# A second round of row maxima in the middle of a slot, and two unread matmuls in each of the first 16 slots

## The chip, the cores and the metric

The kernel runs on all 8 NeuronCores of one Trainium2 chip. Each core takes one of the 8 sequences of the batch and runs the same program; the cores don't talk to each other. The metric is the device time of the slowest core in microseconds (us), median of several runs. In the text PE is TensorE (the matmul engine), DVE is VectorE, ACT is ScalarE, POOL is GpSimd, SP issues DMAs.

## The reference, cut to what matters

One transformer layer for x of 8 x 2048 x 1024. The attention has 16 heads whose scores are a product of two low-rank score matrices, and it is followed by a gated feed-forward network with integer weights:

```python
h = _layernorm(x)
q1, k1 = (h @ Wq1.T).reshape(b, n, 16, 4), (h @ Wk1.T).reshape(b, n, 16, 4)
q2, k2 = (h @ Wq2.T).reshape(b, n, 16, 8), (h @ Wk2.T).reshape(b, n, 16, 8)
v = (h @ Wv.T).reshape(b, n, 16, 64)
logits = einsum('bnhr,bmhr->bhnm', q1, k1) * einsum('bnhr,bmhr->bhnm', q2, k2) * SCALE
attn = softmax(where(causal, -inf, logits))
x = x + einsum('bhnm,bmhd->bnhd', attn, v).reshape(b, n, 1024) @ Wo.T + bo
g = _layernorm(x)
x = x + (silu(g @ wg.T) * (g @ wu.T)) @ wd.T        # hidden size 3072
```

The row maximum of the logits, which a softmax subtracts, has to be known before the exponential of a row is taken.

## The kernel before, in words

**Tiling.** A core's 2048 tokens are cut into 4 chunks of 512 query tokens. After a prologue (first layer norm, projections, expansion of q and k to 32 values a head in `Q33` and `K33`, most of the values `VO`) the program runs through four stages c = 0 to 3, one for each chunk, and a tail. In a stage, 8 pairs of heads p are done one after the other, and for a pair the `NK[c]` = 4, 8, 12 or 16 key tiles i of 128 keys. One (c, p, i) is a **slot**; there are 32, 64, 96 and 128 of them, numbered n = 0 to 319 through the program (`SLOT0` = 0, 32, 96, 192). The head pair with its chunk is G = 8c + p.

**What PE does in a slot**, in this order: `scores` of the slot (two matmuls into `S_PS`, one for each head; in the last four key tiles of a pair four small mask matmuls more); one **round** of row maxima (`maxima`, below); `weigh` of the slot before (two matmuls of `Pt` with `VO` into `PV`; where i is 1 it comes behind the fill); and the slot's share of **fill**: units of a generator (`fill_units`) that walks through the matmuls of everything else: `rb` (spreads the inverted softmax sums), `val` (late values), `wo`, `mean` and `sq`, `gate`, `up`, `down` of the chunk before. A unit is one matmul of 512 columns, or nothing ("rest", "apply": units that only pass time). A slot has 10 or 11 units in stage 1 and 7 or 8 in stage 2. In stage 0 it has none in slots 0 to 15, except one unit (an `rb`) in slots 8 and 12, and two (late values) in each of slots 16 to 31, with an `rb` more in every fourth. Between PE and ACT stands the exponential `Pt` of a slot: `scores` of a slot waits for the exponential of the slot before.

**Row maxima.** For a later pair G, `maxima` computes scores with queries as rows into the two banks `A_PS`, and DVE reduces them (`reduce_round`, a reduce of 2 x up to 512 elements a row into `mpart`). That is a round; a pair needs 4 rounds in chunk 0, 8, 12 and 16 in the others, and after a pair's last round DVE forms `mneg`, which SP transposes and copies into a row of `Q33`. There is only one `A_PS`: `maxima` waits for the reduce of the round before (`a_red`), and the reduce waits for `maxima` (`a_mm`). Rounds are handed out evenly: 40 over the 32 slots of stage 0, 72 over the 64 of stage 1, 104 over the 96 of stage 2, one in each of the first 96 slots of stage 3. So every fourth slot of stage 0 (3, 7, ... 31), every eighth of stage 1 (39, 47, ... 95) and every twelfth of stage 2 (107, 119, ... 191) has **two** rounds, 24 slots in all, and each of them is the last key tile of its pair.

**Fill and its banks.** A group of fill matmuls writes one of two PSUM banks `F_PS`, by turns; `f_free` says that a bank has been read. `gate` banks are read by DVE (`actg`, after ACT's `th`), `wo` and `down` by DVE (`resid`), `up` by ACT (`cen`). Which group DVE reads in which slot is fixed ahead by `done_in`; `section_vec` does it, for `gate` with a lag of 3 units (`late=3`).

In the engine programs the order of a slot is

```python
# PE
scores(c, p, i, n); maxima(*rounds[0], na, A_PS)
if i != 1 and n > 0: weigh(n - 1)
for _ in range(share(c, s + 1) - share(c, s)): next(fill)
if i == 1: weigh(n - 1)
for r in rounds[1:]: maxima(*r, na, A_PS)
# DVE
reduce_round(*rounds[0], na, A_PS)
if n in INVERT: invert_sums(INVERT[n])
for key in done_in(c, n - SLOT0[c], late=3): section_vec(key)
for r in rounds[1:]: reduce_round(*r, na, A_PS)
```

## Time and profile before

| | us |
|---|---|
| median of 3 runs | 1218.07 (1215.96 to 1219.17) |
| the profiled execution | 1220.91 |
| its span, slowest core (7) | 1219.3 |
| spans of the other cores | 1209.2 to 1216.3 |
| PE busy | 1089.5 (89%) |
| DVE busy | 636.7 (52%) |
| ACT busy | 553.4 (45%) |

The span runs from the first to the last instruction of a core; 1.6 us of the execution's own time lie around it. All rows below are of core 7. On it stage 0 begins at 173.6 us, stage 1 at 246.8, stage 2 at 471.2, stage 3 at 750.7 (the start of the exponential of its first slot), and the last exponential starts at 1037.1. PEclk is the granted clock of TensorE as a share of 2.4 GHz: 1.00 is 2.4 GHz and 0.50 is 1.2 GHz; a stretch with a value between has had both.

### The profile page before, as it was taken

Reading aid. Unit: us, or ns where it says so; the run is one execution under the profiler, and the core shown is the slowest. Engines: PE = TensorE matmul, PEld = TensorE weight load, DVE = VectorE, ACT = ScalarE, POOL = GpSimd, SP = SyncE. Lnnn points to the kernel's source line nnn. Section 1 sums busy time; section 2 is a strip of 40 time slices with the busy share of each in tenths; the row PEclk is TensorE's granted clock in tenths of the full one; section 3 lists DMA queues with packets and bytes.
Section 4 is the critical chain, followed back from the end, with each engine's and each line's share of the span. In section 5 each row is a group of like instructions: output and inputs, shape, how many; then the busy total and the mean of one; then the engine's idle time right before and its main releaser. Section 6 shows DMA issues by size and latency. Waiting matters only on the chain.

```text
span 1219.3 us, 20236 instructions; the slowest of 8 cores (1209.2 to 1219.3 us)
## 1 busy us (share of the span) xinstructions
PE 1089.5 (89%) x6240; PEld 440.6 (36%) x6240; DVE 636.7 (52%) x821; ACT 553.4 (45%) x732; POOL 433.0 (36%) x567
## 2 busy tenths in 40 slices
PE   2888878788989999989999999999999999989998
PEld 0333334333333333333333333333333333434443
DVE  1455566777545545765555555776666611441111
ACT  2355644444544433544555443565566565223310
POOL 1234500014445432243444442132333331266651
PEclk9799985977999999989999999999999999999999
DMA  8520241132788788845666885532222253454444
GB/s 221 113 70 1 33 86 31 31 61 48 109 128 124 130 129 157 187 97 118 136 134 128 187 192 127 105 87 89 71 89 71 79 156 113 130 143 144 145 152 125
DMA packets 70918, 136.51 MB, mean 112 GB/s; under 512 B 23264, under 2 KB 23392, under 8 KB 70560
## 3 DMA queue, kind: packets, MB, share of 16 engines
q0 software_dynamic: 41232, 107.77, 42.4%
q1 hardware_dynamic: 29584, 27.45, 7.9%
q8 instruction: 56, 0.92, 0.3%
q14 instruction: 46, 0.38, 0.1%
HBM read 142.32 MB, written 29.36 MB: 141 GB/s over the span
## 4 chain that ended last, share of the span: by engine, by line
PE 73%; DVE 11%; issue 6%; ACT 4%; DMA 3%; POOL 1%; SPq 0%; DVEq 0%; ACTq 0%; POOLq 0%
PE ps L812 26%; PE ps L824 11%; PE ps L749 10%; PE ps L730 6%; DVE mpart L1005 5%; PE ps L682 5%; PE ps L790 4%; PE ps L666 2%; PE ps L633 2%; DMA xf<-xT 1%; ACT Pt L924 1%; PE ps L696 1%; PE ps L801 1%; DVE xn L996 1%; DMA resid<-xT 1%
## 5 line engine op out<-in xcount | busy, mean ns | idle before, releaser
L1005 DVE TENSOR_REDUCE mpart<-ps 128x2 f32<-128x1024 f32 (+2 forms) x320 | 340.7, 1065 | 230.8 <-PE ps L682 143.3
L924 ACT ACTIVATE Pt<-ps 128x1024 bf16<-128x1024 f32 (+1 forms) x320 | 286.6, 896 | 293.0 <-PE ps L730 176.1
L812 PE MATMUL ps<-xn,ring 128*128 128x512 bf16 x1536 | 369.4, 380 | 23.9 <-DVE actg L1094 16.4
L812 PEld LDWEIGHTS ps<-xn,ring 128*128 128x128 bf16 x1536 | 146.5, 98 | 211.2 <-issue 52.2
L594 POOL DMA_DIRECT2D ring<-wscr x187 | 103.2, 552 | 300.3 <-PE ps L812 133.2
L824 PE MATMUL ps<-h,ring 128*128 128x512 bf16 x768 | 183.7, 386 | 2.0 <-DVE resid L1098 1.6
L749 PE MATMUL ps<-Pt,VO 128*128 128x512 bf16 (+3 forms) x640 | 181.4, 367 | 0.0
L682 PE MATMUL ps<-K,Q 33*128 33x512 bf16 (+3 forms) x640 | 118.6, 364 | 46.1 <-DVE mpart L1005 45.2
L1094 DVE SCALAR_TENSOR_TENSOR actg<-th,ps 128x512 f32<-128x512 f32 x96 | 65.8, 686 | 126.6 <-ACT th L962 126.3
L730 PE MATMUL ps<-Q,K 33*128 33x512 bf16 (+3 forms) x640 | 119.5, 369 | 9.7 <-ACT Pt L924 7.8
L563 POOL TENSOR_TENSOR h<-actg,cen 128x512 bf16<-128x512 f32 x96 | 122.7, 1278 | 2.9 <-ACT cen L959 1.3
L824 PEld LDWEIGHTS ps<-h,ring 128*128 128x128 bf16 x768 | 74.9, 99 | 92.3 <-issue 10.4
L959 ACT ACTIVATE cen<-ps 128x512 f32<-128x512 f32 x96 | 57.4, 598 | 75.5 <-PE ps L812 75.3
L962 ACT ACTIVATE th<-ps 128x512 f32<-128x512 f32 x96 | 57.4, 598 | 71.3 <-PE ps L812 71.0
L730 PEld LDWEIGHTS ps<-Q,K 33*128 33x128 bf16 x640 | 31.8, 94 | 139.5 <-issue 139.2
L596 POOL DMA_DIRECT2D ring<-wgT x40 | 23.0, 574 | 153.1 <-PE ps L790 113.3
L749 PEld LDWEIGHTS ps<-Pt,VO 128*128 128x128 bf16 x640 | 39.5, 99 | 72.3 <-issue 60.9
L790 PE MATMUL ps<-attn,ring 128*128 128x512 bf16 x256 | 64.9, 400 | 0.4 <-issue 0.2
L1098 DVE TENSOR_TENSOR resid<-resid,ps 128x512 f32<-128x512 f32 x32 | 21.9, 685 | 79.6 <-PE ps L824 79.6
L696 PE MATMUL ps<-maskrhs_sb,masklhs_sb 64*128 64x64 bf16 x1024 | 61.3, 199 | 0.0
L682 PEld LDWEIGHTS ps<-K,Q 33*128 33x128 bf16 x640 | 34.4, 95 | 74.5 <-issue 74.0
L666 PE MATMUL ps<-wv,xn 128*128 128x512 bf16 x224 | 58.8, 379 | 0.0
(77 smaller groups left out, 875.5 us busy)
## 6 DMA issues: line engine op xcount, KB each, us to landing
ring<-wscr POOLq DMA_DIRECT2D x187, 256.0 KB, 3.2
wscr<-ring POOLq DMA_DIRECT2D x80, 256.0 KB, 5.1
ring<-wgT POOLq DMA_DIRECT2D x40, 256.0 KB, 4.9
ring<-wuT POOLq DMA_DIRECT2D x40, 256.0 KB, 5.0
ring<-wdT POOLq DMA_DIRECT2D x40, 256.0 KB, 5.0
xf<-xT SPq DMA_DIRECT2D x8, 1024.0 KB, 11.1
resid<-xT SPq DMA_DIRECT2D x32, 256.0 KB, 7.9
out<-resid SPq DMA_DIRECT2D x32, 256.0 KB, 4.1
```

Source lines behind the costliest of these rows:

```text
L563: e.tensor_mul(h[m], act_g[m % 2], cen[m % 2]).then_inc(h_mul, 1)
L594: e.dma_start(out=ring[slot], in_=wscr[k // 2][:, k % 2, :]).then_inc(ld_ring[slot], 16)
L666: mm = e.matmul(bank(2 + u % 2), xn[c % 2][:, k * 512 + t * 128:k * 512 + (t + 1) * 128], wv_sb[half][:, k * 512:(k + 1) * 512], start=(k ...
L682: mm = e.matmul(to[:, hh * 512:hh * 512 + wd], Q33[c][p][p0:p0 + 33, qt * 128:(qt + 1) * 128], K33[p][p0:p0 + 33, rd * 512:rd * 512 + wd], ...
L696: mm = e.matmul(to[:, c0:c0 + 64], masklhs_sb[r, m0:m0 + 128], maskrhs_sb[r, kind * 64:kind * 64 + 64], start=False, stop=(half == 1))
L730: mm = e.matmul(S_PS[:, hh * 512 + off:(hh + 1) * 512], K33[p][p0:p0 + 33, i * 128:(i + 1) * 128], Q33[c][p][p0:p0 + 33, off:512], start=T ...
L749: mm = e.matmul(PV[:, hh * 512 + off:(hh + 1) * 512], VO[:, v0:v0 + 128], Pt[n % 2][:, hh * 512 + off:(hh + 1) * 512], start=(i == 0), sto ...
L790: mm = e.matmul(fb, ring[t % RING][:, k * 128:(k + 1) * 128], attn[k], start=(k == 0), stop=(k == 7))
L812: mm = e.matmul(fb, ring[t % RING][:, k * 128:(k + 1) * 128], xn2[k], start=(k == 0), stop=(k == 7))
L824: mm = e.matmul(fb, ring[t % RING][:, k * 128:(k + 1) * 128], h[8 * j + k], start=(j == 0 and k == 0), stop=(j == 2 and k == 7))
L924: e.activation(Pt[n % 2].rearrange("p (a t) -> p a t", a=2)[:, :, off:512], S_PS.rearrange("p (a t) -> p a t", a=2)[:, :, off:512], AF.Exp ...
L1005: e.reduce_max(mpart[G % 2].rearrange("p (a x) -> p a x", a=2)[:, :, qt * 4 + rd:qt * 4 + rd + 1], frm.rearrange("p (a t) -> p a t", a=2)[ ...
```

## The change

Three things are changed. On PE the second round's `maxima` moves from behind a slot's fill to its middle: half the units (rounded down), then the second round, then the rest; `weigh` of an i = 1 slot comes last. On DVE the second `reduce_round` moves ahead of the slot's `section_vec`. And stage 0 gets two units of fill in slots 0 to 15 too: "warm", two matmuls of 128 x 512 of `avg_sb` with `xn[1]` into a fill bank that nobody reads. They wait for `f_free` only from slot 12 on.

```diff
 for _n in range(NS[0]):
-    SHARE0.append(SHARE0[-1] + (1 if _n >= 8 and _n % 4 == 0 else 0) + (2 if _n >= NS[0] - 4 * len(V_LATER) else 0))
+    SHARE0.append(SHARE0[-1] + (1 if _n >= 8 and _n % 4 == 0 else 0) + 2)
 def section0():
-    s = [("rb", 0, m, 4, 1) for m in range(6)]
-    for k, (c, u) in enumerate(reversed(V_LATER)):
-        s.insert(6 - k, ("val", c, u, 8, 8))
+    s = []
+    for n in range(NS[0]):
+        if n >= 8 and n % 4 == 0:
+            s.append(("rb", 0, n // 4 - 2, 4, 1))
+        if n < NS[0] - 4 * len(V_LATER):
+            s.append(("warm", 0, n, 0, 2))
+        elif n % 4 == 0:
+            c, u = V_LATER[n // 4 - (8 - len(V_LATER))]
+            s.append(("val", c, u, 8, 8))
     return s
...
+                        if kind == "warm":
+
+                            k = BANK_NO["rb", 0, 0 if m < 8 else m // 4 - 1]
+                            if k >= 2:
+                                e.wait_ge(f_free[k % 2], k // 2)
+                            for j in range(2):
+                                e.matmul(F_PS[k % 2], avg_sb, xn[1][:, j * 512:(j + 1) * 512], start=True, stop=True)
+                                yield
+                            continue
...
-                        for _ in range(share(c, s + 1) - share(c, s)):
+                        units = share(c, s + 1) - share(c, s)
+                        for _ in range(units // 2):
+                            next(fill)
+
+                        for r in rounds[1:]:
+                            maxima(*r, na, A_PS)
+                            na += 1
+                        for _ in range(units - units // 2):
                             next(fill)
                         if i == 1:
                             weigh(n - 1)
-                        for r in rounds[1:]:
-                            maxima(*r, na, A_PS)
-                            na += 1
...
-                        for key in done_in(c, n - SLOT0[c], late=3):
-                            section_vec(key)
                         for r in rounds[1:]:
                             reduce_round(*r, na, A_PS)
                             na += 1
+                        for key in done_in(c, n - SLOT0[c], late=3):
+                            section_vec(key)
```

What stands on the engines now is shown at three places. In the changed file the lines have other numbers: `maxima` is L682 before and L688 now, `scores` L730 and L736, `weigh` L749 and L755, the masks L696 and L702, `gate` and `up` L812 and L827, the warm matmuls L775.

PE, stage 0, from the `weigh` of slot 2 to that of slot 4, before (slot 3 has the last round of pair 2 ahead of this and the first of pair 3 here; `xn_189` is `xn[1]`):

```order
L749 MATMUL ps<-Pt_111,VO 128x256 x2
L682 MATMUL ps<-K_3_46,Q_0_3_54 128x128 x2
L696 MATMUL ps<-maskrhs_sb,masklhs_sb 128x64 x4
L730 MATMUL ps<-Q_0_1_52,K_1_44 128x512 x2
L696 MATMUL ps<-maskrhs_sb,masklhs_sb 128x64 x4
L682 MATMUL ps<-K_3_46,Q_0_3_54 128x256 x2
L696 MATMUL ps<-maskrhs_sb,masklhs_sb 128x64 x4
L749 MATMUL ps<-Pt_112,VO 128x128 x2
```

and of the change:

```order
L755 MATMUL ps<-Pt_111,VO 128x256 x2
L775 MATMUL ps<-xn_189,avg_sb 128x512
L688 MATMUL ps<-K_3_46,Q_0_3_54 128x128 x2
L702 MATMUL ps<-maskrhs_sb,masklhs_sb 128x64 x4
L775 MATMUL ps<-xn_189,avg_sb 128x512
L736 MATMUL ps<-Q_0_1_52,K_1_44 128x512 x2
L702 MATMUL ps<-maskrhs_sb,masklhs_sb 128x64 x4
L688 MATMUL ps<-K_3_46,Q_0_3_54 128x256 x2
L702 MATMUL ps<-maskrhs_sb,masklhs_sb 128x64 x4
L755 MATMUL ps<-Pt_112,VO 128x128 x2
L775 MATMUL ps<-xn_189,avg_sb 128x512 x2
```

One unread matmul stands on each side of the second round in slot 3, and two behind the `weigh` of slot 4.

PE, stage 2, from the `weigh` in slot 143 to the first round of slot 144, before (pair G = 22; the `ring` tiles are weights):

```order
L749 MATMUL ps<-Pt_111,VO 128x256 x2
L812 MATMUL ps<-xn_7_136,ring_88 128x512
L812 MATMUL ps<-xn_0_129,ring_89 128x512
L812 MATMUL ps<-xn_1_130,ring_89 128x512
L812 MATMUL ps<-xn_2_131,ring_89 128x512
L812 MATMUL ps<-xn_3_132,ring_89 128x512
L812 MATMUL ps<-xn_4_133,ring_89 128x512
L812 MATMUL ps<-xn_5_134,ring_89 128x512
L812 MATMUL ps<-xn_6_135,ring_89 128x512
L682 MATMUL ps<-K_6_49,Q_2_6_73 128x512 x2
L730 MATMUL ps<-Q_2_4_71,K_4_47 128x512 x2
L682 MATMUL ps<-K_6_49,Q_2_6_73 128x512 x2
```

and of the change:

```order
L755 MATMUL ps<-Pt_111,VO 128x256 x2
L827 MATMUL ps<-xn_7_136,ring_88 128x512
L827 MATMUL ps<-xn_0_129,ring_89 128x512
L827 MATMUL ps<-xn_1_130,ring_89 128x512
L827 MATMUL ps<-xn_2_131,ring_89 128x512
L688 MATMUL ps<-K_6_49,Q_2_6_73 128x512 x2
L827 MATMUL ps<-xn_3_132,ring_89 128x512
L827 MATMUL ps<-xn_4_133,ring_89 128x512
L827 MATMUL ps<-xn_5_134,ring_89 128x512
L827 MATMUL ps<-xn_6_135,ring_89 128x512
L736 MATMUL ps<-Q_2_4_71,K_4_47 128x512 x2
L688 MATMUL ps<-K_6_49,Q_2_6_73 128x512 x2
```

The second round moved up by four matmuls; between it and the next round stand now four matmuls and `scores`, where `scores` alone stood.

DVE, stage 1, slots 69 to 72, before (each `mpart` row is the reduce of a round, `actg` reads a `gate` bank; slot 71 has the second reduce of the first `mpart` row, the `actg_164` of gate 13 and the first reduce of the next `mpart` row):

```order
L1094 SCALAR_TENSOR_TENSOR actg_163<-th_161,ps 128x512
L1005 TENSOR_REDUCE mpart_202<-ps 128x2 x2
L1094 SCALAR_TENSOR_TENSOR actg_164<-th_162,ps 128x512
L1005 TENSOR_REDUCE mpart_202<-ps 128x2 x2
L1094 SCALAR_TENSOR_TENSOR actg_163<-th_161,ps 128x512
```

and of the change (reduce is L1024, `actg` L1113):

```order
L1113 SCALAR_TENSOR_TENSOR actg_163<-th_161,ps 128x512
L1024 TENSOR_REDUCE mpart_202<-ps 128x2 x3
L1113 SCALAR_TENSOR_TENSOR actg_164<-th_162,ps 128x512
L1024 TENSOR_REDUCE mpart_202<-ps 128x2
L1113 SCALAR_TENSOR_TENSOR actg_163<-th_161,ps 128x512
```

The second reduce of slot 71 now stands ahead of the reading of gate 13's bank.

## Rows read from the trace of the kernel before

**Rows 1.** Busy time by stretch: length, then PE, PEld, DVE, ACT, POOL, PEclk, DMA.

```profile
173.50:208.00 34.50, 27.99 (x254) 13.26 (x248) 20.83 (x34) 14.24 (x19) 0.00 (x0) 0.54 0.15 36
208.00:247.00 39.00, 29.52 (x260) 14.25 (x260) 27.62 (x40) 18.00 (x25) 0.00 (x0) 0.88 0.13 31
247.00:471.00 224.00, 204.52 (x1252) 83.88 (x1252) 126.06 (x167) 99.20 (x133) 90.54 (x122) 0.94 0.70 109
471.00:751.00 280.00, 255.37 (x1538) 100.33 (x1536) 167.72 (x203) 132.95 (x167) 111.94 (x162) 0.97 0.71 147
```

**Rows 2.** Waits of PE (us, times, longest) in 173:247, 247:471, 471:751.

```profile
PE ps L682 <- DVE mpart L1005: 13.2, 19, 1.5
...
PE ps L682 <- DVE mpart L1005: 10.6, 11, 1.8
...
PE ps L682 <- DVE mpart L1005: 13.8, 12, 1.9
```

**Rows 3.** Timeline, slots 55 and 56 (stage 1): start, length, engine, line, operation.

```profile
319.86 0.22 PE L682 MATMUL ps<-K,Q 33*128 33x128 bf16 x2
...
320.30 2.32 PE L812 MATMUL ps<-xn,ring 128*128 128x512 bf16 x10
...
322.56 0.39 PE L682 MATMUL ps<-K,Q 33*128 33x512 bf16 x2
...
322.78 0.38 PE L730 MATMUL ps<-Q,K 33*128 33x512 bf16 x2
323.06 1.23 DVE L1005 TENSOR_REDUCE mpart<-ps 128x2 f32<-128x1024 f32 x1 [2.38 <-PE ps L682]
...
324.43 0.29 PE L682 MATMUL ps<-K,Q 33*128 33x256 bf16 x2 [1.27 <-DVE mpart L1005]
```

**Rows 4.** Timeline, slots 155 and 156 (stage 2), PE.

```profile
645.64 0.38 PE L682 MATMUL ps<-K,Q 33*128 33x512 bf16 x2
...
646.18 1.67 PE L812 MATMUL ps<-xn,ring 128*128 128x512 bf16 x7
647.79 0.39 PE L682 MATMUL ps<-K,Q 33*128 33x512 bf16 x2
...
649.66 0.29 PE L682 MATMUL ps<-K,Q 33*128 33x256 bf16 x2 [1.27 <-DVE mpart L1005]
```

**Rows 5.** Timeline, slots 71 and 72 (stage 1).

```profile
379.67 2.78 PE L812 MATMUL ps<-xn,ring 128*128 128x512 bf16 x11
...
380.91 0.69 DVE L1094 SCALAR_TENSOR_TENSOR actg<-th,ps 128x512 f32<-128x512 f32 x1 [0.60 <-ACT th L962]
...
382.38 0.39 PE L682 MATMUL ps<-K,Q 33*128 33x512 bf16 x2
```

**Rows 6.** Timeline, the slots behind 107 (stage 2) and in 47 and 48 (stage 1).

```profile
507.13 0.61 PE L682 MATMUL ps<-K,Q 33*128 33x512 bf16 x2 [1.87 <-DVE mpart L1005]
...
294.92 1.50 DVE L1089 TENSOR_TENSOR xn<-cen,rstd 128x512 bf16<-128x512 f32 x2
295.15 0.29 PE L682 MATMUL ps<-K,Q 33*128 33x128 bf16 x2 [1.02 <-DVE mpart L1005]
...
296.34 0.41 DVE L1005 TENSOR_REDUCE mpart<-ps 128x2 f32<-128x256 f32 x1
```

**Rows 7.** Timeline, stage 0: a full round at 1.2 GHz and one at 2.4 GHz.

```profile
206.69 0.61 PE L682 MATMUL ps<-K,Q 33*128 33x512 bf16 x2 [0.67 <-DVE mpart L1005]
...
207.51 1.23 DVE L1005 TENSOR_REDUCE mpart<-ps 128x2 f32<-128x1024 f32 x1
...
215.57 0.39 PE L682 MATMUL ps<-K,Q 33*128 33x512 bf16 x2
...
216.13 1.23 DVE L1005 TENSOR_REDUCE mpart<-ps 128x2 f32<-128x1024 f32 x1 [0.70 <-PE ps L696]
```

**Rows 8.** Busy time of two stretches around slot 16, columns as in Rows 1.

```profile
200.00:210.00 10.00, 8.17 (x72) 4.32 (x70) 7.15 (x12) 4.09 (x6) 0.00 (x0) 0.50 0.16 32
210.00:220.00 10.00, 7.61 (x68) 3.44 (x66) 6.12 (x9) 4.20 (x6) 0.00 (x0) 0.82 0.15 30
```

More of the change, by code:

```diff
@@ L1062, in section_vec @@
                 kind, c, m = key
-                if kind in ("rest", "rstd", "up", "val"):
+                if kind in ("rest", "rstd", "warm", "up", "val"):
                     return
```

## The prediction

> **What bounds the kernel now.** The view of busy time by stretch comes first. PE is busy for 91% of stages 1 and 2 (204.52 of 224, 255.37 of 280) at a clock near 1.00, so there a wait of PE that goes away shortens the span by nearly its length. Stage 0 is another thing: slots 0 to 15 take 34.5 us at a mean clock of 0.54, slots 16 to 31 take 39 us at 0.88, and PE is idle for 6.5 and 9.5 us of them [rows 1]. The view of waits says for what PE stands still: `maxima` waiting for DVE's reduce, 13.2 us in stage 0, 10.6 in stage 1, 13.8 in stage 2 [rows 2]. The timeline shows where. In slot 55 the second round starts at 322.56, `scores` of the next slot at 322.78, and then PE has nothing it may do until the reduce (323.06, 1.23 us long) is over: the next round starts at 324.43 with 1.27 us of idle time before it [rows 3]. The same stands behind slot 155 in stage 2 [rows 4]. So the bound of a slot with two rounds is PE's fill and then one whole round, one after the other.
>
> I call a **loop** the time from the start of one `maxima` to the earliest start of the next: 324.43 - 322.56 = 1.87 us for a round of 1024 elements [rows 3]; the same 1.87 at 647.79 to 649.66 [rows 4]. With a shorter reduce it is shorter: estimated 1.33 us for 512 elements (a reduce of 0.69 as the `actg` of the same size takes, by rows 5) and 1.07 for 256 (0.41 to 0.43, rows 6).
>
> **Second round in the middle, stages 1 and 2.** From the first `maxima` to the first fill matmul 0.54 us pass in slot 155 (0.44 in slot 55, whose round is short); a fill matmul takes (322.56 - 320.30) / 10, near 0.22 us [rows 3, 4]. With u units, half of them h, and loops A and B of the two rounds, the time from the slot's first round to the next slot's first round is
>
> before: 0.5 + 0.22 u + B; after: max(A, 0.5 + 0.22 h) + max(B, 0.22 + 0.22 (u - h) + 0.22), the last two terms being the round itself and `scores`.
>
> Check of the first: slot 55 gives 2.70 + 1.87 = 4.57, and the trace 324.43 - 319.86 = 4.57 [rows 3]; slot 155 gives 3.91, the trace 649.66 - 645.64 = 4.02 [rows 4]. The widths come from `a_rounds`. Then, in us:
> - Slot 55 (256 and 1024 elements, 10 units): 4.57 to 1.60 + 1.87 = 3.47, saves 1.1. Slot 95 (both 1024, 11 units): 4.79 to 3.74, saves 1.05. Slots 63 and 79 (1024, then 512): 4.25 and 4.03 to 3.63 and 3.41, save 0.6 each. Slot 87 (1024, then 256): saves 0.35.
> - Slot 39 (both 1024, 11 units) saves 1.05 by the same sum and some 0.35 more, since today DVE adds `resid` of wo 3 ahead of the second reduce. Slot 107 in stage 2 is of that kind: 1.87 us are waited behind it against the usual 1.27 [rows 6]; 7 units give 0.2 by the sum, and with the 0.6 it saves 0.8.
> - Slot 143 (256, then 1024, 8 units): 4.13 to 3.25, saves 0.9. Slots 155, 167, 179 (both 1024, 7 units) keep two loops, 3.74, against 3.9 to 4.0: 0.25 each. Slot 191: 0.4. Slot 131 (1024, then 256): loses 0.1. Slot 119, with `resid` and `xn` on DVE: I take 0.4.
>
> **What the new order on DVE costs.** `section_vec` now stands behind the second reduce. PE needs a gate's bank again 8 units after the gate's last matmul. Only three of the 16 slots have a gate there; in slots 63 and 143 the bank is wanted in the next slot. In slot 71 it is wanted at unit 9 of 11: `actg` ended at 380.91 + 0.69 = 381.60, when PE came to unit 9 (379.67 + 9 x 0.22) [rows 5]. After the change the second round starts near 380.8, its reduce ends 1.73 us later (0.50 + 1.23), `actg` 0.8 us behind that, so PE stands at unit 9 for some 1.4 us: slot 71 saves 0.1 instead of 1.5. In slot 47 there is no fill (an "apply" stretch), and DVE does two `xn` (294.92, 1.50 us) ahead of the second reduce at 296.34, whose matmuls started at 295.15 [rows 6]. The reduce gets earlier by about 0.6 us, the `xn` and with them POOL's `cen` of the next pair later by about 1.3. I take a loss of 0.5 us, as `gate` 0 comes soon behind; its ends are 0 and 1.3. No DMA is moved past anything on SP or POOL; SP's transposes wait for `mneg`, which slots 39, 95, 107 and 191 deliver earlier or at the same time.
>
> Stage 1: 1.4 - 0.5 + 1.1 + 0.6 + 0.1 + 0.6 + 0.35 + 1.05 = 4.7. Stage 2: 0.8 + 0.4 - 0.1 + 0.9 + 0.75 + 0.4 = 3.15. Together 7.9 us.
>
> **The unread matmuls, stage 0.** 32 matmuls cost 0.22 us each at 2.4 GHz, 6.9 us, and twice that, 13.7 us, at 1.2 GHz. Slots 16 to 31 show what such fill does to the clock, since they carry two matmuls a slot already: it was 0.50 to the end of slot 15 and 0.82 in the ten microseconds in which they begin, and 0.88 over slots 16 to 31 [rows 1, 8]. I take the clock of slots 0 to 15 to rise from 0.54 to 0.85 or more. What that gives: from `maxima` to the start of the reduce 0.82 us pass at 1.2 GHz (206.69 to 207.51) and 0.56 at 2.4 GHz (215.57 to 216.13) for the widest round [rows 7]; over the four widths I take 0.19 us a round. The 20 rounds of slots 0 to 15 would give 3.8 us if the loop alone set the pace. It doesn't everywhere: in the first slot of each pair the exponential of 1024 elements does, and DVE has the `attn` products of slots 8 and 12. And the matmuls have to fit: at 2.4 GHz a round's loop of some 1.5 us holds `maxima`, `weigh`, two unread matmuls and `scores`, 0.2 + 0.3 + 0.45 + 0.2 = 1.15 us, so they are covered by the reduce; if DVE's reduce were not the cover they would cost their 6.9 us. I take 2 us saved, between 0 and 4. The second round's place changes nothing in stage 0: with one matmul ahead instead of two PE waits for the first reduce either way.
>
> **Sum.** 7.9 + 2 = 10 us, from the profiled execution's 1220.9 to 1210.9. That execution lies 2.8 us above the median of the runs, so the forecast is 1218.1 - 10 = **1208**.
>
> **A rule against it.** In slots 0 to 15 the granted clock was 0.54 while PE worked in short groups with waits between, 27.99 of 34.5 us [rows 1]. The Trainium skill ("TensorE: Matmul & The Clock Gate", section "A second HAM failure mode: psum-queue depth-cycling") says that where PE idles briefly between groups of matmuls the clock swings between the two levels and the throughput is that of a re-warmed engine again and again. By this rule the new fill, with a wait for the reduce in every loop, would leave the clock swinging, and stage 0 would save half of what I take or nothing, which is the second rival. The trace of slots 16 to 31 agrees with it in kind: 0.88, not 1.00.
>
> **The rivals.**
> - The forecast: the waits behind the double slots shrink as summed, and the clock rises. 60%. Own range 1205 to 1212.
> - The clock keeps swinging or stays low for part of slots 0 to 15, and the unread matmuls eat what it gives; only the 7.9 us or less come: 1210 to 1214, say 1212. For it: 0.54 now, with PE busy for 27.99 of 34.5 us [rows 1]. Against it: 0.82 as soon as the late values began [rows 8]. 16%.
> - The new waits on DVE take most of the gain in stages 1 and 2: `wo`, `down` and `xn` late by a reduce in slots 39, 47, 107 and 119 as gate 13 is in slot 71, four more times 1.4 us = 5.6. Then 1208 + 5.6, near 1214, or 1216 with stage 0 at nothing. For it: `section_vec` really is a whole reduce later. Against it: those banks are wanted 8 units later or more. 9%.
> - More than summed: the clock stays at 1.00 from slot 0 through 31 (another 2 us each half), and PE's shorter idle times spare one or two drops in stages 1 and 2 (0.94 and 0.97 [rows 1]): 1201. 9%.
> - Slower: the clock stays at 1.2 GHz through slots 0 to 15, and the unread matmuls, which stand behind `weigh` and ahead of `scores`, are exposed. They cost 13.7 us, less what lies in idle time: 6.5 us at most [rows 1], nothing if they push `scores` and so the exponential. From +7.2 to +13.7, against the 7.9 saved: 1217 to 1224. It decides (slower than before) once more than 7.9 of 13.7, 58%, is exposed. Against it: PE then has no idle time left, and slots 16 and 17 were just such slots when the clock rose. 6%.
>
> **How the numbers follow.** 0.3% is 3.7 us, about what a measurement of this kernel can tell from no change: below 1214.4 is faster, above 1221.7 slower. Faster: the forecast, the case of 1201, the clock rival and a third of the DVE rival, less the tails: 0.84. Slower: 0.03, the worse half of the last. Same: 0.13. The range reaches from 1202 to 1215: it leaves out the last rival and tails of the DVE one and of 1201, under 2 in 10, and takes in 0 and 4 us for stage 0 and both ends of slot 47.
>
> **What would show it.** PEclk of slots 0 to 15 at 0.8 or more, and the stretch 1 to 3 us shorter. PE's wait for `mpart` down from 10.6 to about 5 in stage 1, and from 13.8 to about 9 in stage 2, now split between the second round and the next (0.3 behind slot 55's). A wait of about 1.4 us of a `gate` matmul for `actg` in slot 71 that wasn't there. Stage 3 and the tail unchanged, within 1 us. I am wrong if the clock of slots 0 to 15 stays near 0.5, or if waits for `resid`, `xn` or `actg` grow by more than 3 us in stages 1 and 2.

## The result and the profile after

The changed kernel takes 1211.03 us (median of 6 runs, 1207.51 to 1212.87) against 1217.18 for the kernel before in the same comparison: ratio 0.9953, 95% interval 0.9939 to 0.9967, so 0.47% faster, some 6 us where 10 were forecast. A second comparison on another chip (e9 below) gave 0.9949 (0.9935 to 0.9963). Some executions of every kernel here are some per cent longer, with the cores of one die or of both at a lower granted clock; the ratios and intervals leave these out, the medians in us hold them. The profiled execution is 1212.28 us against 1220.91. Its slowest core is now core 1. The page begins so:

```profile
span 1210.5 us, 20304 instructions; the slowest of 8 cores (1197.3 to 1210.5 us)
...
PE 1090.2 (90%) x6272; PEld 439.9 (36%) x6272; DVE 636.8 (53%) x821; ACT 549.8 (45%) x732; POOL 433.0 (36%) x567
```

What matters stands in the first line: the cores have drifted apart, 13 us from fastest to slowest against 10 before. The kernel before was itself wide in its profiled execution: in the comparison of e9 the cores lie 5.5 us apart on average before, and 9.8 us with the change. There the mean of the 8 cores fell by 8.7 us (1210.99 to 1202.28) and the slowest core by 7.1 (1214.1 to 1207.0). The metric sees the slowest.

To see where the time went I cut each core's span at the starts of the exponentials of slots 0, 16, 32, 96, 192 and 319 and took the median over the 8 cores (worked out from the traces, us). e3 is the changed kernel with one group of DMAs issued earlier, and e9 is the changed kernel once more:

| | slots 0-15 | 16-31 | stage 1 | stage 2 | stage 3 | tail |
|---|---|---|---|---|---|---|
| before | 34.5 | 38.9 | 223.9 | 276.7 (275.8 to 280.0) | 286.6 | 180.9 |
| changed | 31.3 | 39.3 | 220.0 | 275.8 (272.0 to 280.2) | 283.8 | 181.2 |
| changed, e9 | 32.6 | 38.8 | 220.7 | 277.1 (272.3 to 279.7) | 283.8 | 181.3 |
| e3 | 31.3 | 39.3 | 220.0 | 273.7 (272.6 to 276.0) | 283.8 | 182.2 |

So slots 0 to 15 won 3.2 us, stage 1 3.9, stage 3 2.8 (none forecast), and stage 2 won 0.9 in the median and nothing on the cores that set the time. In e9 these are 2.0, 3.2, 2.8 and a loss of 0.4. Stage 0 as a whole fell from 73.3 us to 71.1 in both. Busy time by stretch on core 1, which answers to [rows 1]; the columns are length, PE, PEld, DVE, ACT, POOL, PEclk, DMA:

```profile
171.70:203.00 31.30, 25.33 (x283) 12.86 (x280) 20.80 (x34) 14.02 (x19) 0.00 (x0) 1.00 0.16 40
203.00:243.00 40.00, 32.05 (x260) 14.96 (x260) 27.63 (x40) 17.25 (x24) 0.00 (x0) 0.83 0.12 31
243.00:464.40 221.40, 204.49 (x1254) 83.19 (x1254) 127.66 (x169) 98.21 (x134) 90.48 (x122) 0.95 0.68 110
```

On core 1 the clock of slots 0 to 15 is 1.00 (it was 0.54 on core 7). Not every core has that: five are at 1.00 and take 31.3 us, two at 0.95 (32.6 and 32.8 us) and one at 0.90 (33.7); before, all were at 0.52 to 0.57. Slots 16 to 31, where nothing was added, are at 0.82 to 0.95 over the cores (median 0.87) against 0.84 to 0.88 before (0.85). PE's waits in the windows 171:243, 243:464 and 464:745 on core 1, which answer to [rows 2] (us in total, times, longest):

```profile
PE ps L688 <- DVE mpart L1024: 12.0, 18, 1.1
...
PE ps L827 <- DVE actg L1113: 6.6, 8, 1.4
PE ps L688 <- DVE mpart L1024: 5.7, 8, 1.0
...
PE ps L688 <- DVE mpart L1024: 8.3, 17, 1.5
```

The waits for `mpart` came out at 5.7 and 8.3, where 5 and 9 were forecast; PE's wait for `actg` in stage 1 is 6.6 us against 4.9 before. In the last window two waits are new: DVE stands 4.8 us for a DMA and PE 2.8 us for DVE behind it; their rows come below. How a double slot looks now is shown by slot 55, which answers to [rows 3] (PE, core 1):

```profile
314.59 0.22 PE L688 MATMUL ps<-K,Q 33*128 33x128 bf16 x2
...
315.04 1.24 PE L827 MATMUL ps<-xn,ring 128*128 128x512 bf16 x5
316.21 0.39 PE L688 MATMUL ps<-K,Q 33*128 33x512 bf16 x2
316.53 1.25 PE L827 MATMUL ps<-xn,ring 128*128 128x512 bf16 x5
...
318.08 0.28 PE L688 MATMUL ps<-K,Q 33*128 33x256 bf16 x2
```

The second round has five fill matmuls on either side, and the next slot's round carries no idle time any more. 318.08 - 314.59 = 3.49 us, forecast 3.47, before 4.57.

**Double slots one by one.** From the start of a double slot's exponential to that two slots on; median over the 8 cores, before and changed, in us:

| slots | before | changed | won | forecast |
|---|---|---|---|---|
| 39, 40 | 7.31 | 6.59 | 0.7 | 1.4 |
| 47, 48 | 6.35 | 5.57 | 0.8 | -0.5 |
| 55, 56 | 7.67 | 6.59 | 1.1 | 1.1 |
| 63, 64 | 7.56 | 7.01 | 0.55 | 0.6 |
| 71, 72 | 8.01 | 7.91 | 0.1 | 0.1 |
| 79, 80 | 8.01 | 8.00 | 0 | 0.6 |
| 87, 88 | 6.86 | 6.58 | 0.3 | 0.35 |
| 95, 96 | 9.07 | 6.14 | 2.9 | 1.05 |
| 107, 108 | 8.85 | 7.26 | 1.6 | 0.8 |
| 119, 120 | 7.93 | 9.09 | -1.2 | 0.4 |
| 131, 132 | 6.23 | 6.38 | -0.15 | -0.1 |
| 143, 144 | 6.42 | 5.59 | 0.8 | 0.9 |
| 155, 167, 179 | 6.26, 6.04, 6.20 | 6.01, 5.75, 5.91 | 0.8 | 0.75 |
| 191, 192 | 6.64 | 5.92 | 0.7 | 0.4 |

The model of the two loops hits 55, 63, 71, 87, 131, 143, 155, 167 and 179 to 0.1 us. Slots 39 and 40 differ from core to core before: 7.3 us on seven cores and 9.0 on core 7. Much of what the model misses is one thing, the granted clock behind a wait, which slots 95 and 96 show. Before (PE, core 1 of that trace):

```profile
463.45 2.54 PE L824 MATMUL ps<-h,ring 128*128 128x512 bf16 x11
...
468.06 0.39 PE L682 MATMUL ps<-K,Q 33*128 33x512 bf16 x2 [1.48 <-DVE mpart L1005]
...
468.57 3.19 PE L824 MATMUL ps<-h,ring 128*128 128x512 bf16 x7
```

The same slot before on core 2:

```profile
465.82 0.39 PE L682 MATMUL ps<-K,Q 33*128 33x512 bf16 x2 [1.48 <-DVE mpart L1005]
...
466.27 1.67 PE L824 MATMUL ps<-h,ring 128*128 128x512 bf16 x7
```

And after (PE, core 1):

```profile
464.11 0.38 PE L688 MATMUL ps<-K,Q 33*128 33x512 bf16 x2
...
464.55 1.67 PE L839 MATMUL ps<-h,ring 128*128 128x512 bf16 x7
```

Before, on core 1, eleven fill matmuls took 2.54 us (2.4 GHz), and behind a wait of 1.48 us the next seven took 3.19 (1.2 GHz); without the wait the same seven take 1.67. But on core 2 the same wait of 1.48 us was followed by seven in 1.67 us: there the clock didn't fall. Six cores took 9.07 us for the two slots and two (2 and 6) took 7.44, so of the 2.9 us won some 1.3 are the wait and 1.6 the clock behind it, and the second part came on six cores of eight. Slots 197 and 198 in stage 3 show the same from the other side. Before (PE, core 0) and after (PE, core 1):

```profile
760.93 0.42 PE L682 MATMUL ps<-K,Q 33*128 33x512 bf16 x2 [1.02 <-DVE mpart L1005]
...
762.11 2.68 PE L790 MATMUL ps<-attn,ring 128*128 128x512 bf16 x6
```

```profile
758.38 0.39 PE L688 MATMUL ps<-K,Q 33*128 33x512 bf16 x2 [1.02 <-DVE mpart L1024]
...
759.15 1.46 PE L805 MATMUL ps<-attn,ring 128*128 128x512 bf16 x6
```

The wait of 1.02 us is in both, and the one of 0.57 us ahead of it too; only the clock behind them differs. The two slots take 6.92 us on six cores before and on three after (6.87 to 6.95), and 5.28 on the others. What decides whether the clock falls behind a given wait, no run here shows. From slot 200 to 319 both kernels take 264.78 us, the same to the hundredth.

In the other direction, the clock falls in slot 119 or 120 on seven of the eight cores with the change, and did so on two before. The pair takes 7.9 us before where the clock holds and 9.8 where it falls, and with the change 7.5 and 8.6 to 9.6; so at a clock that holds it won the 0.4 that was forecast, and with the falls the median lost 1.2. And slots 79 and 80 won nothing because another wait stood behind: PE's wait for `actg` in slot 80 grew from 0.62 to 1.10 us.

**What the change gave back in stage 2.** Slots 97 to 105 went from 23.9 to 27.7 us (median over cores). SP and DVE of core 1 in the changed kernel (SPq rows are DMA issues):

```profile
465.41 1.14 SPq L472 DMA_TRANSPOSE mrow<-mneg  x1
...
473.17 0.68 SPq L478 DMA_DIRECT2D Q<-mrow  x1
...
474.63 6.37 SPq L465 DMA_DIRECT2D resid<-xT  x8
...
483.30 0.75 DVE L1096 SCALAR_TENSOR_TENSOR resid<-ps,bo_sb,resid 128x512 f32<-128x512 f32 x1 [4.83 <-DMA resid<-xT]
...
484.36 0.59 PE L805 MATMUL ps<-attn,ring 128*128 128x512 bf16 x2 [2.81 <-DVE resid L1096]
...
487.63 3.19 PE L805 MATMUL ps<-attn,ring 128*128 128x512 bf16 x7
```

and before, core 1 of that trace:

```profile
468.41 1.20 SPq L466 DMA_TRANSPOSE mrow<-mneg  x1
...
475.89 5.40 SPq L459 DMA_DIRECT2D resid<-xT  x8
...
483.52 0.75 DVE L1077 SCALAR_TENSOR_TENSOR resid<-ps,bo_sb,resid 128x512 f32<-128x512 f32 x1 [0.31 <-PE ps L790]
```

The transpose now starts 3.0 us earlier, but the eight loads of `resid` only 1.3 us earlier: in SP's order they stand behind the two `Q` rows, and these wait for the transpose to land. That took 7.8 us here (465.41 to 473.17) and 6.0 before (the first `Q` row went out at 474.43), and the difference is what is missing between 3.0 and 1.3; why it landed later no run shows. Before, DVE came to the first `resid` when PE had it ready (0.31 us of idle time); now it stands 4.83 us for the load, PE 2.81 for DVE, and a later seven matmuls take 3.19 us. Core 1 ends 280.2 us of stage 2 with that wait at 4.8 us, core 3 279.7 with 4.4; cores 2, 4 and 6, which show no wait for this load, take 272.0 to 272.8. In the kernel before only cores 2, 6 and 7 had it (0.9, 4.0 and 1.2 us), and core 6 has the longest stage 2 there, 280.0. The chain that ended last in the changed kernel runs through it:

```profile
474.63 8.57 DMA resid<-xT
```

### The profile page after: what moved, and what is told of

It is laid out like the page before. It is cut to its first block, busy times and chain, and to the rows that moved or that the text cites. A ratio compares the mean times of both kernels' runs of the same rounds, so it can differ in the third digit from the quotient of the medians.

```text
span 1210.5 us, 20304 instructions; the slowest of 8 cores (1197.3 to 1210.5 us)
## 1 busy us (share of the span) xinstructions
PE 1090.2 (90%) x6272; PEld 439.9 (36%) x6272; DVE 636.8 (53%) x821; ACT 549.8 (45%) x732; POOL 433.0 (36%) x567
## 4 chain that ended last, share of the span: by engine, by line
PE 73%; DVE 12%; issue 7%; ACT 4%; DMA 2%; POOL 1%; DVEq 0%; SPq 0%; ACTq 0%; POOLq 0%
PE ps L827 26%; PE ps L839 11%; PE ps L755 10%; PE ps L736 7%; DVE mpart L1024 5%; PE ps L688 5%; PE ps L805 4%; PE ps L672 2%; PE ps L639 2%; DMA xf<-xT 1%; ACT Pt L943 1%; PE ps L816 1%; PE ps L702 1%; DVE xn L1015 1%; DVE actg L1113 1%
## 5 line engine op out<-in xcount | busy, mean ns | idle before, releaser
L1024 DVE TENSOR_REDUCE mpart<-ps 128x2 f32<-128x1024 f32 (+2 forms) x320 | 340.5, 1064 | 221.4 <-PE ps L688 136.2
L827 PE MATMUL ps<-xn,ring 128*128 128x512 bf16 x1536 | 370.8, 381 | 25.7 <-DVE actg L1113 18.3
L827 PEld LDWEIGHTS ps<-xn,ring 128*128 128x128 bf16 x1536 | 145.7, 98 | 212.5 <-issue 55.3
L839 PE MATMUL ps<-h,ring 128*128 128x512 bf16 x768 | 182.2, 382 | 2.0 <-DVE resid L1117 1.7
L755 PE MATMUL ps<-Pt,VO 128*128 128x512 bf16 (+3 forms) x640 | 178.7, 362 | 0.0
L688 PE MATMUL ps<-K,Q 33*128 33x512 bf16 (+3 forms) x640 | 116.2, 356 | 33.8 <-DVE mpart L1024 32.2
L1113 DVE SCALAR_TENSOR_TENSOR actg<-th,ps 128x512 f32<-128x512 f32 x96 | 65.8, 685 | 123.4 <-ACT th L981 123.1
L736 PE MATMUL ps<-Q,K 33*128 33x512 bf16 (+3 forms) x640 | 117.7, 364 | 9.3 <-ACT Pt L943 7.2
L736 PEld LDWEIGHTS ps<-Q,K 33*128 33x128 bf16 x640 | 31.4, 93 | 145.7 <-issue 145.7
L755 PEld LDWEIGHTS ps<-Pt,VO 128*128 128x128 bf16 x640 | 39.6, 99 | 73.1 <-issue 61.5
L702 PE MATMUL ps<-maskrhs_sb,masklhs_sb 64*128 64x64 bf16 x1024 | 58.7, 193 | 0.0
L688 PEld LDWEIGHTS ps<-K,Q 33*128 33x128 bf16 x640 | 34.4, 95 | 58.8 <-issue 58.4
```

The lines of the kernel that those rows point to most:

```text
L688: mm = e.matmul(to[:, hh * 512:hh * 512 + wd], Q33[c][p][p0:p0 + 33, qt * 128:(qt + 1) * 128], K33[p][p0:p0 + 33, rd * 512:rd * 512 + wd], ...
L736: mm = e.matmul(S_PS[:, hh * 512 + off:(hh + 1) * 512], K33[p][p0:p0 + 33, i * 128:(i + 1) * 128], Q33[c][p][p0:p0 + 33, off:512], start=T ...
L755: mm = e.matmul(PV[:, hh * 512 + off:(hh + 1) * 512], VO[:, v0:v0 + 128], Pt[n % 2][:, hh * 512 + off:(hh + 1) * 512], start=(i == 0), sto ...
L827: mm = e.matmul(fb, ring[t % RING][:, k * 128:(k + 1) * 128], xn2[k], start=(k == 0), stop=(k == 7))
L839: mm = e.matmul(fb, ring[t % RING][:, k * 128:(k + 1) * 128], h[8 * j + k], start=(j == 0 and k == 0), stop=(j == 2 and k == 7))
L1024: e.reduce_max(mpart[G % 2].rearrange("p (a x) -> p a x", a=2)[:, :, qt * 4 + rd:qt * 4 + rd + 1], frm.rearrange("p (a t) -> p a t", a=2)[ ...
```

## The experiments

e1 to e4 ran on one chip, e5 to e8 on a second and e9 to e11 on a third, each beside the kernel before; ratios are to that.

**e1, the unread matmuls alone.** The kernel before with `SHARE0`, `section0` and the "warm" units of the change, order of the rounds as before.

```diff
-    SHARE0.append(SHARE0[-1] + (1 if _n >= 8 and _n % 4 == 0 else 0) + (2 if _n >= NS[0] - 4 * len(V_LATER) else 0))
+    SHARE0.append(SHARE0[-1] + (1 if _n >= 8 and _n % 4 == 0 else 0) + 2)
```

> Only the two unread matmuls in slots 0 to 15; the second round stands behind the fill and DVE's order is as before. If the parts are independent: slots 0 to 15 take 31.3 us as in the changed kernel (34.5 before) at a clock of 1.00, slots 16 to 31 within 1 us of before, stages 1 and 2 as before but for what the DMA of resid gives back; 2 to 3 us less than before in all, 1214 to 1215. If the saving in slots 0 to 15 comes from the new place of the second round instead, the clock rises and the stretch stays at 33 us or more.

Measured: 1212.38 us, ratio 0.9982 (0.9972 to 0.9991), which is 2.2 us. Slots 0 to 15 take 30.7 us and stage 0 as a whole 70.0 (73.3 before); the other stages are within 0.4 us of before. The mean of the cores fell by 3.2 us, the slowest core by 2.9 on average. This part is worth 2 to 3 us, as expected, and it does not need the other.

**e2, the order alone.** The kernel before with the second round in the middle on PE and ahead of `section_vec` on DVE, no unread matmuls.

```diff
-                        for _ in range(share(c, s + 1) - share(c, s)):
+                        units = share(c, s + 1) - share(c, s)
+                        for _ in range(units // 2):
                             next(fill)
```

> Only the two orders (PE's second round in the middle, DVE's second reduce ahead of section_vec); no unread matmuls. If the parts are independent: slots 0 to 15 take 34 to 34.5 us at a clock near 0.54, stage 1 is shorter by 2.5 to 4 us, and in stage 2 slots 95 to 97 and 107 to 108 win about 5 us of which the wait for the resid load takes back 3 to 5 on most cores; 3 to 4 us less than before in all, 1213 to 1214. The rival, that the warm clock is a condition for the gain of the order, gives 0 to 1 us here.

Measured: 1211.90 us, 0.9983 (0.9973 to 0.9992). That is 2.1 us, where 3 to 4 were expected. Stage 1 falls to 221.2 and stage 3 to 283.9, but stage 2 stays at 277.1 (273.3 to 280.3), and all 8 cores show DVE's wait for the `resid` load, 2.8 to 4.1 us. Here the new wait eats the gain of stage 2 in the median. The clock of slots 0 to 15 is 0.51 to 0.57, so the order needs no warm clock there to win in stages 1 and 3.

**e3, the wait taken away.** The changed kernel, but SP issues the eight `resid` loads of stage 2 ahead of `max_rows(G + 1)`, whose `Q` rows wait for the transpose. The loads keep their own wait (for the exponential of slot 96).

```diff
+                    if c == 2 and p == 0:
+                        e.wait_ge(s_exp, SLOT0[2])
+                        for m in range(8):
+                            load_resid(1, m)
                     if nxt:
                         max_rows(G + 1)
...
-                    if c == 2 and p == 0:
-                        e.wait_ge(s_exp, SLOT0[2])
-                        for m in range(8):
-                            load_resid(1, m)
```

> The changed kernel, and SP issues the eight resid loads of chunk 1 (stage 2) ahead of the copy of the row of maxima of pair 17 instead of behind it, so that they don't wait for the transpose to land. DMA theory (the time saved up to slot 100 is waited again for that load, 3.2 to 4.8 us on cores 0, 1, 3 and 7): the wait of DVE for the load goes to 0 on all cores, slots 100 to 104 take about 15 us instead of 20 on core 1, stage 2 is 272 to 273 us on every core instead of 272 to 280, and the kernel takes 1206 to 1208. Rival (the missing gain lies in DVE's new order, the load only shows what waits anyway): the wait goes but slots 100 to 110 keep their length, 1210 to 1212.

Measured: 1204.94 us, 0.9925 (0.9912 to 0.9938). SP and DVE, core 1:

```profile
460.47 1.16 SPq L472 DMA_TRANSPOSE mrow<-mneg  x1
...
463.93 6.87 SPq L465 DMA_DIRECT2D resid<-xT  x8
...
474.01 0.75 DVE L1096 SCALAR_TENSOR_TENSOR resid<-ps,bo_sb,resid 128x512 f32<-128x512 f32 x1 [0.47 <-PE ps L805]
```

The loads start 3.5 us behind the transpose instead of 9.2, and the first `resid` waits for PE again. No core waits for the load; stage 2 falls to 273.7 (272.6 to 276.0), where 272 to 273 was expected on every core. What is left is a second DMA that the change exposed. In slot 100 DVE stands for `dcol`, the softmax sums that SP turns to columns, and PE stands for DVE (core 1; the row that stands alone is the same work on core 1 of the kernel before, without a wait):

```profile
469.00 0.20 DVE L1072 RECIPROCAL dinv<-dcol 128x8 f32<-128x8 f32 x1 [0.78 <-DMA dcol<-un]
...
469.95 0.60 PE L794 MATMUL ps<-ident_sb,dexp 128*128 128x128 bf16 x4 [0.65 <-DVE dexp L1076]
```

```profile
479.67 0.60 PE L779 MATMUL ps<-ident_sb,dexp 128*128 128x128 bf16 x4
```

All 8 cores of e3 have it, 0.7 to 2.1 us on DVE, and all 8 of the changed kernel, 0.2 to 1.4; no core of the kernel before has. Slot 100 takes 4.79 us in e3 and 2.84 before, and slots 97 to 105 take 25.9 against 23.9. No run took this wait away.

**e4, the same edit without the change.** The kernel before with SP's eight loads moved as in e3.

```diff
+                    if c == 2 and p == 0:
+                        e.wait_ge(s_exp, SLOT0[2])
+                        for m in range(8):
+                            load_resid(1, m)
                     if nxt:
                         max_rows(G + 1)
```

> The kernel before with the same earlier resid loads. DMA theory: before, only two cores waited for the load (4.0 and 1.2 us on cores 6 and 7 of the profiled execution), so the kernel gains 1 to 3 us, less than the changed kernel does. If the load matters in both alike: the same gain in both. Slot 101 to 104 stay at 11.5 us on cores that didn't wait.

Measured: 1214.57 us, 1.0003 (0.9993 to 1.0012), where a gain of 1 to 3 us was expected. No core waits for the load here. None does in e1 either, which has the loads and the order of the rounds where they stood; so the waits of 0.9, 4.0 and 1.2 us on cores 2, 6 and 7 of the profiled execution of the kernel before were not there in a second one. Moving the loads is worth nothing to the kernel before and about 0.25% to the changed one (by ratios taken on different chips): the wait was exposed by the change itself.

**e5, DVE in the old order.** e3, but with `section_vec` ahead of the second reduce again.

```diff
+                        for key in done_in(c, n - SLOT0[c], late=3):
+                            section_vec(key)
                         for r in rounds[1:]:
                             reduce_round(*r, na, A_PS)
                             na += 1
-                        for key in done_in(c, n - SLOT0[c], late=3):
-                            section_vec(key)
```

> The kernel of e3 (changed, with the earlier resid loads), but on DVE the second reduce stands behind section_vec again as before; PE keeps the second round in the middle. If DVE's new order costs what the prediction said: slots 71 and 72 get shorter by 1.2 to 1.4 us (no wait of a gate matmul for actg there), slots 39, 40, 107 and 108 longer by 0.3 to 1 us each pair since resid is added ahead of the reduce; in all within 1.5 us of e3, 1204 to 1206. If the missing part of the gain in stages 1 and 2 were DVE's order, it would be 3 us or more faster than e3, 1202 or less.

Measured: 1213.12 us, 0.9987 (0.9978 to 0.9997), against 0.9937 for e6 on the same chip and 0.9925 for e3; 1204 to 1206 us was expected, or less. Against e3, slots 71 and 72 win 1.27 us (7.91 to 6.64), as the cost of the stall said. But 39 and 40 lose 1.8, 63 and 64 1.1, 95 and 96 1.9, 119 and 120 2.2, 191 and 192 2.8 (most of it in slot 192, which is why stage 3 is back at 286.7); 107 and 108, and 143 and 144, lose 0.4 each. Slots 39 and 40 on core 5:

```profile
262.60 0.39 PE L688 MATMUL ps<-K,Q 33*128 33x512 bf16 x2 [0.83 <-DVE mpart L1024]
...
263.93 0.75 DVE L1096 SCALAR_TENSOR_TENSOR resid<-ps,bo_sb,resid 128x512 f32<-128x512 f32 x1 [1.12 <-PE ps L805]
...
265.12 1.22 DVE L1024 TENSOR_REDUCE mpart<-ps 128x2 f32<-128x1024 f32 x1
...
266.49 0.23 PE L688 MATMUL ps<-K,Q 33*128 33x128 bf16 x2 [1.77 <-DVE mpart L1024]
...
266.83 4.20 PE L805 MATMUL ps<-attn,ring 128*128 128x512 bf16 x11
```

The second round's matmuls end at 262.60 + 0.39, near 263.0; the reduce starts at 265.12, since DVE waits for a `wo` bank and adds `resid` first. PE then stands 1.77 us, and eleven matmuls take 4.20 us, most of them at 1.2 GHz. On two other cores the clock falls there too (10.1 us for the two slots); on the other five it does not, and the loss is the 1.8 us of the wait alone.

**e6, stage 0 without the middle.** e3, but in stage 0 the second round stands behind the fill as before.

```diff
-                        for _ in range(units // 2):
+                        first = units // 2 if c > 0 else units
+                        for _ in range(first):
                             next(fill)
```

> The kernel of e3, but in stage 0 the second round stands behind the fill again (in stages 1 and 2 in the middle). If the middle costs time in stage 0, as slots 0 to 15 of e1 (30.7 us) against the changed kernel (31.3) say: slots 0 to 15 take 30.7 us, slots 19, 23, 27 and 31 get shorter by some 0.4 us, of which the slots behind them give back a part; 0.5 to 1.5 us less than e3 in all. If those 0.6 us came from the clock's phase: no difference.

Measured: 1207.47 us, 0.9937 (0.9925 to 0.995), against e3's 0.9925. Slots 0 to 15 take 32.0 us (30.7 to 32.3) against 31.3 in e3, but 32.6 in e5 and e8, which ran on the same chip with the round in the middle. Stage 0 as a whole takes 70.3 us here and 70.0 in e1, the two with the round last, and 70.7 to 71.7 in e3, e5, e8 and e9. That hints at a cost of up to 1 us of the middle in stage 0; with cores of one execution 2 us apart it stays open.

**e7, one unread matmul instead of two.** e3 with one "warm" unit in each of slots 0 to 15.

```diff
-            s.append(("warm", 0, n, 0, 2))
+            s.append(("warm", 0, n, 0, 1))
```

> The kernel of e3 with one unread matmul in each of slots 0 to 15 instead of two. If it is the clock that gives the saving in stage 0 and one matmul is too little to hold it: the clock of slots 0 to 15 falls to 0.5 to 0.8 and they take 32.5 to 34.5 us, 1 to 3 us more than e3. If the clock holds at 1.00: the same 31.3 us or up to 0.5 us less, as the matmuls themselves are hidden behind the reduce.

Measured: 1207.90 us, 0.9953 (0.994 to 0.9966). Slots 0 to 15 take 34.8 us in the median, as long as with none, and 37.4 and 37.9 us on cores 0 and 3, where the clock is 0.57 and 0.53. Busy time from 167 to 203 us on core 1, first e7, then the changed kernel:

```profile
167.00:203.00 36.00, 28.87 (x281) 13.89 (x278) 21.54 (x35) 14.97 (x20) 0.00 (x0) 0.76 0.13 35
```

```profile
167.00:203.00 36.00, 28.31 (x303) 13.90 (x300) 23.25 (x38) 16.44 (x23) 0.00 (x0) 1.00 0.14 35
```

With two, PE does 22 matmuls more in the window and is busy for less time. The clock is 1.00 with two and 0.76 with one on this core, and 0.76 is worth nothing here.

**e8, unread matmuls in stage 1.** e3 with an unread matmul in every third unit of the "rest" and "apply" stretches, in which PE has no fill, in stage 1's slots.

```diff
+                        idle = kind in ("rest", "apply") and c == 0
...
+                            if idle and j % 3 == 0:
+                                e.matmul(F_PS[k % 2], avg_sb, K33[7][:, 0:512], start=True, stop=True)
                             yield
```

> The kernel of e3, and in stage 1 every third unit of the empty stretches (rest and apply, slots 32 to 36 and 44 to 51) issues an unread matmul of 512 columns, some 37 in all. If those stretches lose time to the clock (0.71 over 242 to 256 us and 0.77 over 285 to 306 us on core 1 of e3): the clock there rises to 0.9 or more and slots 32 to 52 get shorter by 1 to 3 us. If the reduces set their pace: the clock rises and the stretches keep their length or grow by up to 2 us.

Measured: 1207.11 us, 0.9936 (0.9923 to 0.9949). Busy time of the stretch 244 to 465 us on core 3, e8 and then e3:

```profile
244.00:465.00 221.00, 206.86 (x1302) 85.63 (x1299) 126.90 (x166) 98.64 (x134) 92.15 (x125) 1.00 0.70 115
```

```profile
244.00:465.00 221.00, 205.56 (x1266) 83.74 (x1266) 128.52 (x169) 99.50 (x135) 91.73 (x125) 0.95 0.73 113
```

The clock of stage 1 rises to 0.99 to 1.00, and the stage takes 222.2 us against 220.0. DVE's and ACT's work in the same window is a little less, so they are behind, not ahead. Of the 2.2 us, 1.7 are in slot 32 (3.09 to 4.81 us), where the unread matmuls stand ahead of `scores` and are not covered by any wait: from `rb` to `scores` 2.8 us pass (240.20 to 243.00) and 1.0 in e3 (242.99 to 243.98). PE, core 3, where L850 is the unread matmuls:

```profile
240.97 2.10 PE L850 MATMUL ps<-K,avg_sb 128*128 128x512 bf16 x5
243.00 0.39 PE L736 MATMUL ps<-Q,K 33*128 33x512 bf16 x2
```

So what a higher clock gives has to be set against the time of the matmuls that buy it.

**e9, the changed kernel again**, unedited, on the chip of e10 and e11.

> The changed kernel once more, beside the two below on one chip, so that the effect of the earlier resid loads can be read on the same chip. 0.995 of before (0.9939 to 0.9967 on the first chip); if the chip of e3 was merely a better one for the change, this one is at 0.992 to 0.993 too.

Measured: 1209.63 us, 0.9949 (0.9935 to 0.9963). The first result repeats.

**e10, slot 71 repaired.** e3, with `section_vec` ahead of the second reduce in slot 71 alone.

```diff
+                        late_keys = done_in(c, n - SLOT0[c], late=3)
+                        if n == 71:
+                            for key in late_keys:
+                                section_vec(key)
```

> The kernel of e3, and in slot 71 alone DVE reads gate 13's bank ahead of the second reduce. If the stall there is what the prediction said (1.4 us of a gate matmul waiting for actg): slots 71 and 72 are 1.3 us shorter in sum and nothing else changes, 0.1% faster than e3, near 0.9915 of before. If the time is given back within stage 1 by the waits for actg that follow: the same time as e3.

Measured: 1206.13 us, 0.9917 (0.9903 to 0.993). The timeline of slot 71 on core 1, first of the changed kernel:

```profile
374.26 1.04 PE L827 MATMUL ps<-xn,ring 128*128 128x512 bf16 x4
374.44 1.23 DVE L1024 TENSOR_REDUCE mpart<-ps 128x2 f32<-128x1024 f32 x1 [1.03 <-PE ps L688]
...
375.58 0.68 DVE L1113 SCALAR_TENSOR_TENSOR actg<-th,ps 128x512 f32<-128x512 f32 x1
...
376.51 0.59 PE L827 MATMUL ps<-xn,ring 128*128 128x512 bf16 x2 [1.21 <-DVE actg L1113]
```

and of e10:

```profile
369.12 0.69 DVE L1113 SCALAR_TENSOR_TENSOR actg<-th,ps 128x512 f32<-128x512 f32 x1 [0.60 <-ACT th L981]
...
369.37 1.47 PE L827 MATMUL ps<-xn,ring 128*128 128x512 bf16 x6
369.73 1.22 DVE L1024 TENSOR_REDUCE mpart<-ps 128x2 f32<-128x1024 f32 x1
```

The six matmuls of the second half run through without the 1.21 us between them, the pair of slots takes 6.64 us instead of 7.91, and the reduce is covered all the same. Stage 1 is 218.8 us. Against e9 on the same chip (0.9949) this is e3's repair and the slot together; against e3 (0.9925) the slot's part is within the noise of the ratios, and it is the trace that shows it.

**e11, a third matmul in slots 16 to 31.** e3 with one more unread matmul in slots 17 to 19, 21 to 23, 25 to 27 and 29 to 31. The expectation speaks of the kernel of e10, but the kernel that ran leaves out e10's edit for slot 71: its trace has 7.91 us for slots 71 and 72, as e3's, and 220.2 us for stage 1.

```diff
+                        if c == 0 and s >= 16 and i > 0:
+                            k = BANK_NO["rb", 0, s // 4 - 2]
+                            if i == 1:
+                                e.wait_ge(f_free[k % 2], k // 2 + 1)
+                            e.matmul(F_PS[k % 2], avg_sb, xn[1][:, 0:512], start=True, stop=True)
```

> The kernel of e10, and a third matmul (unread, 512 columns) in slots 17 to 19, 21 to 23, 25 to 27 and 29 to 31, where the clock still falls (0.84 over 203 to 242 us on core 1 of e3). If the clock is what those slots lose: it rises to 0.95 or more and slots 16 to 31 take 37 to 38 us instead of 39.2. If the reduces and attn products of DVE set the pace: the clock rises and the stretch stays at 39 us or grows by up to 1 us.

Measured: 1205.09 us, 0.9900 (0.9882 to 0.9919). Slots 16 to 31 take 39.1 us (37.4 to 39.35) against 39.3 in e3 and 38.8 in e10, and their clock is 0.91 to 0.95 against 0.82 to 0.91 in e3 and 0.83 to 0.95 in e10. So the clock rose a little, short of the 0.95 that was expected, and the time did not follow; e10 and e11 can't be told apart in all (0.9917 and 0.9900). They are the fastest versions, 0.8 to 1.0% under the kernel before, and no run has both of their edits.

## Why the forecast of 1208 came near, and which of its steps failed

**The step that failed** is the one sentence on DMAs: "No DMA is moved past anything on SP or POOL", with "SP's transposes wait for `mneg`" taken as the whole of the matter. Nothing was moved in SP's order, and that was the trouble. PE and DVE came 3 us earlier to stage 2, the loads of `resid` only 1.3, because in SP's order they hang behind the landing of a transpose, which itself took 1.8 us longer. A load that had been hidden by the slowness of others became the wait. By e3 against the changed kernel (0.9925 against 0.9949 and 0.9953) it costs about 3 us, some 0.0026 of 1215; e4 shows that it cost nothing before. My own condition ("wrong if waits for `resid` grow by more than 3 us") was met on cores 0, 1 and 3 (3.2, 4.8 and 4.4 us from nothing). It is the main part of the gap between the 10 us forecast and the 6 measured: with it gone, e3 is 9 us under the kernel before. A second transfer, `dcol`, became a wait in the same slots and is still there in e3.

That 1208 came near is in part luck. Stage 3 won 2.8 us where nothing was summed, and the pairs of slots 95 and 107 won twice their terms or more; this stood against the waits for the two transfers and against slots 79 and 119.

**Stage 0, unread matmuls**: forecast 2 us, 0 to 4. Measured over stage 0 as a whole 2.2 us in the changed kernel, twice, and, as a part by itself, 0.18% or 2.2 us (e1). Mechanism and size were right. Inside it the clock of slots 0 to 15 rose further than the 0.85 taken, to 0.90 to 1.00, and the stretch won 3.2 us (2.0 in e9). The step "The second round's place changes nothing in stage 0" is not borne out and not refuted (e6). The rule I had set against it, the Trainium skill's "TensorE: Matmul & The Clock Gate", section "A second HAM failure mode: psum-queue depth-cycling", has a clock that swings where PE idles briefly between groups. Slots 0 to 15 of the changed kernel do not bear it out on five of the eight cores: 1.00, with PE idle for 6 of 31.3 us on core 1. The three other cores (0.90 and 0.95), slots 16 to 31 (0.82 to 0.95) and e7 (0.53 to 0.76) agree with it in kind. By e7, two unread matmuls a slot is the least of what was tried that works.

**Stages 1 and 2, the second round in the middle**: forecast 7.9 us. Stages 1 and 2 together won 4.8 in the changed kernel and 7.0 in e3. The sum over the double slots in the table is 9.0, because the slots behind them gave part of it back, slot 100 above all: from slot 95 to 105 the kernel before takes 32.96 us, the changed one 33.83 and e3 31.99. The loop arithmetic was good to 0.1 us in nine slots of sixteen. The undersized terms are 95 (2.9 for 1.05) and 107 (1.6 for 0.8). The missing one is slots 197 and 198 in stage 3 (1.6 us); with the 1.3 us of slot 192, which lies in stage 3 but belongs to the pair of 191, it makes stage 3's 2.8 where "within 1 us" was said. The prediction prices a wait by its length alone, and on most cores the wait in slot 96 was followed by a stretch at 1.2 GHz that cost as much again. In the other direction slot 119 lost 1.2 where 0.4 was to be won, as the clock now falls there on more cores, and 79 won nothing where 0.6 was forecast, as PE then waits for `actg`, a term that the sum leaves out. Slot 47 won 0.8 where a loss of 0.5 was taken; with the single slots behind it, slots 47 to 53, it comes to a loss of 0.1 (24.26 to 24.40).

**The new order on DVE** was booked as a cost in slots 71 and 47 and as a small gain in 39 and 107. Slot 71 came out as worked out (a stall of 1.21 us for 1.4, won 0.1), and e10 got 1.3 us back; the 1.5 that the slot was to save without the stall is not added up in the prediction. But the order as a whole is not a cost. e5 puts the old order back and most of the gain goes, 0.9987 against 0.9937 and 0.9925. At slot 39, where DVE still waits for a `wo` bank when the second round is ready, the reduce has to go first. Seven pairs of the sixteen lose time in the old order and one, slot 71, wins; the forecast gave only 0.35 and 0.6 us to the order as a gain. The total hid it, because the formula for the two loops took a reduce that starts at once, which only the new order gives.

**The rivals.** That the clock of slots 0 to 15 keeps swinging is out on five cores and holds in part on the other three (0.90 and 0.95). That `section_vec`'s delay takes the gain is out but for slot 71 (e5, e10). That the unread matmuls are exposed is out in slots 0 to 15: the stretch got shorter with them, and PE is busy for 25.3 us of it and was for 28.0 without. That more than summed would come, because drops of the clock are spared, was right for slots 95, 107 and 198; in all less came.

## What to carry to other kernels

When a change makes one engine earlier, go through the program order of every queue that did not change, and ask for each transfer that was just in time which wait ahead of it does not get earlier with the rest. A wait of PE can cost twice its length where the clock falls behind it, and whether it falls differs from core to core for the same wait, so read a wait's cost from the matmuls behind it, on all cores. When the metric is the slowest of eight, one profiled execution of the kernel before is thin ground: three of its cores had a DMA wait that no core of e1 has, where rounds and loads have the same order. And when work on the engine that is waited for can go in two orders, the choice is one for each slot: here the reduce first wherever the order made a difference, but for slot 71.
